# Sums over dimensions: four blocks added up by accumulating DMAs before one VectorE reduce per tile

### What does this kernel compute?

```python
def _L0_rec_ref(x, W0, W1, W2, b0, b1, b2):      # x: (2048, 39, 16)
    h = x
    outs = []
    for i, S in enumerate([128, 128, 128]):
        Fk = h.shape[1]
        Wr = Ws[i].reshape(F0, Fk, S)
        out = relu(einsum('bfd,bgd,fgs->bsd', x, h, Wr) + bs[i][None, :, None])
        if i != n_layers - 1:
            h, direct = (out[:, :S // 2], out[:, S // 2:])
        else:
            direct = out
        outs.append(direct)
    return jnp.sum(jnp.concatenate(outs, axis=1), axis=-1)   # over the 16 dimensions
...
e = jnp.stack([tbl_0[ids[:, 0]], ..., tbl_38[ids[:, 38]]], axis=1)
z = _L0_rec_ref(e, ...)
h = jnp.concatenate([z, dense_ctx], axis=1)
h = jnp.maximum(h @ W_top1 + b_top1, 0.0)
h = jnp.maximum(h @ W_top2 + b_top2, 0.0)
y = h @ W_top3
```

### What does the change do?

direct01 and direct2 of a block are no longer reduced by VectorE. DMAs issued from GpSimd's queue copy the first block's direct rows into sums01 (sums2) and add those of the next three onto them, 512 columns wide, elementwise. VectorE then sums the four dimensions once per tile. ScalarE, ahead of writing direct rows into a buffer again, waits for the DMA of the block that used it. For the last block of the kernel no DMA is used: VectorE reduces the sum of three blocks and the last block on their own and adds the two. The add of layers 0 and 1 stands after GpSimd's second p_lo of a step, that of layer 2 after its fourth.

```diff
-SUM01_AFTER = 5
+ADD01_AFTER, ADD2_AFTER = 1, 3
+SUMS_AFTER = 3
...
-        part01 = sb("part01", [P, BPT, P])
-        part2 = sb("part2", [P, BPT, P])
+        sums01 = sb("sums01", [P, COLS])
+        sums2 = sb("sums2", [P, COLS])
+        last01 = sb("last01", [P, P])
+        last2 = sb("last2", [P, P])
...
+            def add_direct01(m, r, t):
+
+                pool.wait_ge(group_read, group_index(1, m) + 1)
+                if r % BPT == 0:
+                    if r >= BPT:
+                        pool.wait_ge(z01_ready, t)
+                    pool.sem_inc(adds_begun, 1)
+                    nc.gpsimd.dma_start(sums01[:, :], direct01[:, r % 2, :]).then_inc(summed01, 16)
+                else:
+                    pool.wait_ge(summed01, m * 16)
+                    pool.sem_inc(adds_begun, 1)
+                    nc.gpsimd.dma_start(sums01[:, :], direct01[:, r % 2, :],
+                                        accum_op=ALU.add).then_inc(summed01, 16)
+
+            def add_direct2(m, r, t):
...
+                    nc.gpsimd.dma_start(sums2[:, :], direct2[:, :], accum_op=ALU.add).then_inc(summed2, 16)
...
                 for i, w in enumerate(work):
                     part_slot(*w)
+                    if i == ADD01_AFTER and r >= 1:
+                        add_direct01(n - 1, r - 1, t if r % BPT >= 1 else t - 1)
+                    if i == ADD2_AFTER and r >= 2:
+                        add_direct2(n - 2, r - 2, t if r % BPT >= 2 else t - 1)
...
-            for i in p_slots[2]:
+            for n, i in enumerate(p_slots[2]):
                 part_slot(2, BLOCKS - 1, BLOCKS - 1, i)
+                if n == ADD2_AFTER:
+                    add_direct2(BLOCKS - 2, BLOCKS - 2, TILES - 1)
...
                     if layer == 0 and r >= 2:
-                        act.wait_ge(reduced, m - 1)
+                        act.wait_ge(summed01, m * 16 - 16)
...
                     if r >= 1:
-                        act.wait_ge(parts2, m)
+                        act.wait_ge(summed2, m * 16)
...
-            def sum_block(direct, part, slot):
-                return nc.vector.tensor_reduce(
-                    part[:, slot, :], direct.rearrange("p (d b) -> p b d", d=DB), AX.X, ALU.add)
-
-            def sum_tile(part, z):
-                return nc.vector.tensor_reduce(z[:, :], part[:, :, :].rearrange("p j b -> p b j"), AX.X, ALU.add)
...
+            def sum_dims(direct, z):
+                return nc.vector.tensor_reduce(z[:, :], direct.rearrange("p (d b) -> p b d", d=DB), AX.X, ALU.add)
+
+            def sum01(m, t):
+
+                dve.wait_ge(summed01, m * 16 + 16)
+                if not (isinstance(t, int) and t == 0):
+                    dve.wait_ge(z_written, t * 32)
+                sum_dims(sums01[:, :], z01).then_inc(z01_ready, 1)
...
+            def sum_last01():
+
+                dve.wait_ge(summed01, (BLOCKS - 1) * 16)
+                dve.wait_ge(z_written, (TILES - 1) * 32)
+                sum_dims(sums01[:, :], last01).then_inc(last_parts, 1)
+                dve.wait_ge(group_read, group_index(1, BLOCKS - 1) + 1)
+                sum_dims(direct01[:, (BLOCKS - 1) % 2, :], z01).then_inc(last_parts, 1)
+                dve.wait_ge(last_parts, 2)
+                nc.vector.tensor_tensor(z01[:, :], z01[:, :], last01[:, :], ALU.add).then_inc(z01_ready, 1)
...
-                    if i == SUM01_AFTER and r >= 2:
-                        sum01(n - 1, r - 1, t if r % BPT >= 1 else t - 1)
 
                 def after_slot_of_layer2(i):
-                    if i == EARLY_SUM01_AFTER and r == 1:
-                        sum01(0, 0, 0)
+                    if i == SUMS_AFTER and r >= BPT and r % BPT == 0:
+                        sum01(n - 1, t - 1)
+                    if i == SUMS_AFTER and r >= BPT and r % BPT == 1:
+                        sum2(n - 2, t - 1)
...
                 products(1, n, r, after_slot_of_layer1)
-                if r >= 2:
-                    sum2(n - 2, r - 2, t if r % BPT >= 2 else t - 1)
...
-            sum2(BLOCKS - 2, BLOCKS - 2, TILES - 1)
-            sum01(BLOCKS - 1, BLOCKS - 1, TILES - 1)
-            sum2(BLOCKS - 1, BLOCKS - 1, TILES - 1)
+            sum_last01()
+            sum_last2()
```

More of the change, by code:

```diff
@@ L82 @@
 EARLY_READ0_AFTER = (3, 5, 5)
-EARLY_SUM01_AFTER = 3
 EARLY_EMB_AFTER = 7
 WRAP = FIELDS + (K0 - 1) * DELTAS
-assert all(KINDS[1][i] != "D" for i in (*READ0_AFTER, READ2_AFTER, READ_X_AFTER, SUM01_AFTER))
+assert all(KINDS[1][i] != "D" for i in (*READ0_AFTER, READ2_AFTER, READ_X_AFTER))
 assert all(KINDS[2][i] != "D" for i in (*READ1_AFTER, READ2_AFTER, EMB_AFTER, *FIRST_AFTER))
@@ L263, in build @@
         hidden_ready = [sem(f"hidden_ready{layer}") for layer in (1, 2)]
-        reduced = sem("reduced")
-        parts01 = sem("parts01")
-        parts2 = sem("parts2")
+        summed01 = sem("summed01")
+        summed2 = sem("summed2")
+        last_parts = sem("last_parts")
+        adds_begun = sem("adds_begun")
         z01_ready = sem("z01_ready")
@@ L487, in part_slot @@
                                         p_hi[:, at, :, :].bitcast(F32), ALU.subtract).then_inc(lo_ready, 1)
+            def add_direct01(m, r, t):
[11 more added lines that the diff above has]
+            def add_direct2(m, r, t):
+                pool.wait_ge(group_read, group_index(2, m) + 1)
+                if r % BPT == 0:
+                    if r >= BPT:
+                        pool.wait_ge(z2_ready, t)
+                    pool.sem_inc(adds_begun, 1)
+                    nc.gpsimd.dma_start(sums2[:, :], direct2[:, :]).then_inc(summed2, 16)
+                else:
+                    pool.wait_ge(summed2, m * 16)
+                    pool.sem_inc(adds_begun, 1)
+                    nc.gpsimd.dma_start(sums2[:, :], direct2[:, :], accum_op=ALU.add).then_inc(summed2, 16)
             p_slots = [[i for i in range(SLOTS[layer]) if KINDS[layer][i] == "P"] for layer in range(3)]
@@ new lines, in sum01, with sum2 @@
+            def sum01(m, t):
[3 more added lines that the diff above has]
+                sum_dims(sums01[:, :], z01).then_inc(z01_ready, 1)
+            def sum2(m, t):
+                dve.wait_ge(summed2, m * 16 + 16)
+                if not (isinstance(t, int) and t == 0):
+                    dve.wait_ge(z_written, t * 32)
+                sum_dims(sums2[:, :], z2).then_inc(z2_ready, 1)
@@ L876, in _, with sum_last2 @@
+            def sum_last2():
+                dve.wait_ge(summed2, (BLOCKS - 1) * 16)
+                sum_dims(sums2[:, :], last2).then_inc(last_parts, 1)
+                dve.wait_ge(group_read, group_index(2, BLOCKS - 1) + 1)
+                sum_dims(direct2[:, :], z2).then_inc(last_parts, 1)
+                dve.wait_ge(last_parts, 4)
+                nc.vector.tensor_tensor(z2[:, :], z2[:, :], last2[:, :], ALU.add).then_inc(z2_ready, 1)
             dve.wait_ge(gathered, 16 * FIELDS)
```

### What did one profiled run look like?

The page is one execution under the profiler, slowest core; times in us unless marked ns, Lnnn a source line. Parts: engine busy times, 40 slices in busy tenths (PEclk is TensorE's granted clock), DMA queues, the critical chain, the costliest instruction groups (busy, mean ns, idle before and its releaser), DMA issues.

```text
span 2494.7 us, 32447 instructions
## 1 busy us (share of the span) xinstructions
PE 2397.2 (96%) x8188; PEld 1521.5 (61%) x8188; DVE 2265.1 (91%) x2500; ACT 1775.6 (71%) x2445; POOL 1968.5 (79%) x1207
## 2 busy tenths in 40 slices
PE   0599999999999999999999999999999999999999
PEld 0356666666666666666666666666666666666666
DVE  0579999999999999999999999999999999999984
ACT  1567777777777777777777777777777677777764
POOL 6769798787979878797887878798787888866560
PEclk9799999999999999999999999999999999999999
DMA  2545544454544545455454545444454544544330
GB/s 63 146 107 128 129 124 126 119 138 114 127 127 121 128 119 132 117 123 134 121 128 119 134 117 124 131 121 127 119 133 117 124 131 115 128 122 124 90 94 11
DMA packets 194592, 296.36 MB, mean 119 GB/s; under 512 B 41315, under 2 KB 55907, under 8 KB 194382
## 3 DMA queue, kind: packets, MB, share of 16 engines
q1 hardware_dynamic: 174582, 290.81, 42.6%
q0 software_dynamic: 19968, 5.15, 3.3%
q10 hardware_dynamic: 8, 0.01, 0.0%
HBM read 285.98 MB, written 9.84 MB: 119 GB/s over the span
## 4 chain that ended last, share of the span: by engine, by line
PE 69%; POOL 13%; issue 8%; DVE 6%; ACT 3%; DMA 1%; SPq 0%; DVEq 0%; ACTq 0%; POOLq 0%
PE acc L998 65%; POOL p_lo L486 8%; POOL emb L475 6%; DVE prod L829 3%; ACT hid L564 2%; DVE d_lo L840 1%; DVE prod L809 1%; PE x_rep L976 1%; ACT p_hi L594 1%; ACT direct L577 0%; DVE stage L835 0%; PE hid L1047 0%; ACT d_hi L602 0%; PE acc L1063 0%; PE hid L1048 0%
## 5 line engine op out<-in xcount | busy, mean ns | idle before, releaser
L486 POOL TENSOR_TENSOR p_lo<-prod,p_hi 128x1024 fp32r<-128x1024 f32 x576 | 1368.2, 2388 | 298.4 <-ACT p_hi L594 292.8
L829 DVE TENSOR_TENSOR prod<-hid,x_copy 128x1024 f32<-128x1024 f32 x1024 | 1226.6, 1214 | 28.2 <-POOL p_lo L486 9.6
L998 PE MATMUL acc<-prod,w_sb 128*128 128x512 f32 (+1 forms) x2688 | 1229.0, 593 | 1.0 <-ACT direct L577 1.0
L998 PEld LDWEIGHTS acc<-prod,w_sb 128*128 128x128 f32 (+1 forms) x2688 | 504.3, 189 | 464.5 <-issue 425.8
L564 ACT ACTIVATE hid<-acc,b_sb 32x512 f32<-32x512 f32 x1024 | 659.7, 644 | 153.3 <-DVE prod L829 110.2
L475 POOL DMA_INDIRECT emb<-tbl_in,ids_tile x624 | 597.4, 957 | 159.2 <-issue 139.0
L594 ACT ACTIVATE p_hi<-prod 128x1024 fp32r<-128x1024 f32 x576 | 608.0, 1056 | 125.3 <-DVE prod L829 120.7
L998 PE MATMUL acc<-p_hi,w_hi 128*128 128x512 f32 x1152 | 555.2, 482 | 19.1 <-ACT direct L577 11.2
L602 ACT ACTIVATE d_hi<-stage 128x512 fp32r<-128x512 f32 x512 | 305.2, 596 | 252.0 <-DVE stage L835 246.9
L998 PE MATMUL acc<-p_hi,w_lo 128*128 128x512 f32 x1152 | 452.4, 393 | 0.0
L840 DVE TENSOR_TENSOR d_lo<-stage,d_hi 128x512 fp32r<-128x512 f32 x512 | 350.1, 684 | 79.5 <-ACT d_hi L602 79.3
(11 more groups left out here) (67 smaller groups left out, 723.8 us busy)
## 6 DMA issues: line engine op xcount, KB each, us to landing
x_copy<-x_scratch SPq DMA_DIRECT2D x1280, 128.0 KB, 3.5
x_shift<-x_scratch SPq DMA_DIRECT2D x441, 234.0 KB
emb<-tbl_in,ids_tile POOLq DMA_INDIRECT x624
x_scratch<-x_t SPq DMA_DIRECT2D x64, 78.0 KB
x_scratch<-x_t SPq DMA_DIRECT2D x64, 40.0 KB
z_scratch<-z SPq DMA_DIRECT2D x32, 64.0 KB
x_copy<-w_split_in SPq DMA_DIRECT2D x1, 1664.0 KB
x_copy<-z_scratch SPq DMA_DIRECT2D x2, 768.0 KB, 5.9
```

What stands on the lines that cost most here:

```text
L486: nc.gpsimd.tensor_tensor(p_lo[:, at, :, :], prod[:, pos, :, :], p_hi[:, at, :, :].bitcast(F32), ALU.subtract).then_inc(lo_ready, 1)
L829: nc.vector.tensor_tensor(prod[:, slot, :, :], left.unsqueeze(1).to_broadcast([P, PAIR, COLS]), x_copy[:, r % XC, pair * PAIR:(pair + 1) * ...
L998: return nc.tensor.matmul(bank, w, rhs, start=first, stop=last)
```

### How fast was the old version?

| | us |
|---|---|
| time, median of 3 (2496.3 to 2498.21) | 2496.87 |
| profiled execution: its own time | 2496.56 |
| profiled execution: span | 2494.7 |
| TensorE (PE) busy | 2397.2 (96%) |
| VectorE (DVE) busy | 2265.1 (91%) |
| GpSimd (POOL) busy | 1968.5 (79%) |
| ScalarE (ACT) busy | 1775.6 (71%) |
| DMA, software queue (GpSimd's gathers) | 3.3% of 16 engines' span |
| DMA, hardware queue | 42.6% of 16 engines' span |

### What happened to the run time?

New time over old: 1.0165, so slower.

The change makes the kernel slower: 2538.16 us (median of 4, 2536.78 to 2540.48) against 2497.36 us (median of 4), a ratio of 1.0165 with a 95% interval of 1.0151 to 1.0178. The profiled execution has a span of 2535.0 us.

A forecast was written before the change was run, and what follows sets the result against it. The prediction took TensorE to bound the kernel, in blocks of 36.34 us. To 2497 us it added 2 for the start and 1 for single waits and took off 1 for the end: 2499 us, range 2491 to 2530.

The forecast's parts named there:

- TensorE bounds the steady block at 36.34 us, so VectorE's relief shortens nothing: Steady state: TensorE's blocks follow every 36.34 us without waiting for VectorE, so taking 2.1 us per block off VectorE shortens none.
- An add costs GpSimd about 1.2 us: GpSimd's queue: an adding DMA costs about what a gather does, 0.95 us plus 0.22 us of gap.
- 9.4 us of adds fit into 13.3 us of idle time per tile, and an add would have to cost over 1.66 us to hurt: GpSimd per tile: 9.4 us of adds fit inside 13.3 us of waits for ScalarE; only adds over 1.66 us slow it.
- GpSimd falls behind by 1.4 us in three steps of four and catches up in the fourth, and the rings absorb most of it: Twelve-gather blocks: 0.9 us spare, 2.3 us of adds; the 1.4 us lag is mostly absorbed by raw-product rings and VectorE's lead.
- VectorE's new lead would absorb it: Steady blocks: VectorE, relieved to about 90% busy, gains a lead that with the rings absorbs most of GpSimd's 1.4 us lag.
- The start costs 2 us and the end gains 1: Start: two or three adds in GpSimd's chain cost about 2 us; end: fewer reduces gain about 1 us.

### Why was the prediction wrong?

The prediction was 2499 us, no change, with 2491 to 2530 us; measured were 2538.16 us. The main cause is GpSimd's occupancy. Two DMA issues per step, about 1.1 us each with their gaps, raise what GpSimd needs in a step with twelve gathers from about 35.5 us to 38.0 us, over the 36.34 us that TensorE needs. TensorE then waits for the last p_lo, the last of the nine low parts that GpSimd makes for it in a step, and such a step lasts 37.9 us. Two of the four steps of a tile pay 1.6 us in full and a third up to 1.1 us, which adds up to 41.6 us over 12 tiles (5.8 us before, behind three odd pauses of GpSimd). Shown by runs: with the adds left out and everything else of the change kept, 2496.43 us; with one add per step, 2493.45 us; with GpSimd's own elementwise adds of 1.29 us and no summing DMA at all, 2551.14 us; with all eight adds of a tile issued in its step with four gathers, 2530.48 us, and the loss moved into that step.

Point by point:

- "TensorE bounds the steady block at 36.34 us, so VectorE's relief shortens nothing": this held. With the relief alone, the adds left out, the ratio to before is 0.9997 (0.9988 to 1.0007).
- "An add costs GpSimd about 1.2 us": this held too. Its record is 0.99 us, and the step with two adds grew as two times 1.1 us and a little more for the p_lo, 2.436 us instead of 2.389 on the mean. By the Trainium skill, Perfetto Trace Analysis, section "DMA Instruction — SWDGE (GPSIMD)", such a record ends when the descriptors are made and not when the data has moved; the trace agrees, with 0.99 us of record and a median of 5.7 us from issue to landing.
- "9.4 us of adds fit into 13.3 us of idle time per tile, and an add would have to cost over 1.66 us to hurt": the sum is right and the conclusion false. After the change GpSimd was still idle for 9.2 us per tile, 8.45 us of it in one piece after the last p_lo of the step with four gathers, while TensorE's steps were 3.5 us per tile over their least. An average over a tile was used as a limit that applies step by step.
- "GpSimd falls behind by 1.4 us in three steps of four and catches up in the fourth, and the rings absorb most of it": this is the step that failed. The size per step was nearly right (1.6 us), though in two steps of four: from last p_lo to last p_lo a tile's gathers fall 12, 12, 9 and 6. But a lag is only absorbed as far as GpSimd is ahead of TensorE, and that was 1.0 to 1.4 us before the change: its last p_lo ended 27.8 to 28.2 us after a step's beginning, and TensorE waits when it ends later than 29.2 us after. With one add per step the lead shrank by 0.4 us in the first step with twelve gathers, and that step stayed at 36.34 us. With two adds the step behind GpSimd's idle time already ends with its last p_lo at 28.7 to 30.3 us, the lead is mostly or wholly used up, and the two steps with twelve gathers show their 1.6 us in full. Catching up is no repayment: TensorE has no step shorter than 36.34 us, so what it waited stays lost. The prediction gave no size for what it let be absorbed.
- "VectorE's new lead would absorb it": VectorE was indeed ahead, but its lead ends at ScalarE's p_hi; p_lo is made after it, on the queue that was late.
- "The start costs 2 us and the end gains 1": the start cost nothing. TensorE's sixth step begins at 201.95 us, against 201.93 us before, and the 4.2 us that it is less busy between 100 and 400 us are in the main the first two steps with twelve gathers, 37.95 and 37.98 us. The end, from TensorE's last step on, is 2.1 us shorter.

Spreading the gathers over the steps, 10, 10, 10, 4 and 5 in the idle stretch behind the four, with all adds kept, brought three steps of four back to 36.34 us but the kernel only to 2520.99 us. So the per-step excess accounts for what was lost there, yet removing it let another wait through. Once per tile VectorE stands still for 2.9 to 5.6 us with no releaser in the trace, where its tile loop begins again, and p_hi and p_lo then start late. The wait is in every kernel with the new VectorE program, also in the one without adds, which loses 0.2 us by it in all. In the changed kernel itself it ended at 1426.24 us while GpSimd was busy with gathers until 1430.40 us, so it was not what TensorE waited for. With the gathers spread it is: in 12 tiles of 13 the step behind it was longer than 36.34 us by the length of VectorE's wait less 1.9 to 2.3 us. With one of the two adds also moved behind the ninth p_lo of a step, the kernel took 2518.21 us, no change, and in 11 tiles the excess was the wait less 3.3 to 3.5 us: the 1.1 us gained were lost to a wait that had grown from 3.8 to 5.1 us on the mean. That is read from the traces of these kernels; no run took VectorE's wait away, and why it grew is open.

### What carries over to other kernels?

Where one engine is saturated and a second one feeds it in order, compare the feeder's need with the saturated engine's need step by step, from one last result to the next, not per loop body: idle time in a light step can't pay for an overload in a heavy one, beyond the lead that the feeder has (1.0 to 1.4 us here). A DMA issued from GpSimd is work for GpSimd, 0.99 us for an adding one here, so moving a sum from an engine with no influence on the end to one with 0.8 us of spare in its fullest step is a loss. And before moving work, test what the relief is worth by leaving the work out: here it was nothing.

### What did the runs show of the hardware?

Adding DMAs of 256 KB from SBUF to SBUF, issued every 18 us or so beside 125 GB/s of other loads, cost those loads little: x_copy landed a median of 2.9 us after its issue against 3.5 us before, and VectorE waited for x_shift 10.6 us in all between 800 and 2000 us, where it had not waited before. TensorE's waits show none of it. GpSimd's issue of an adding DMA took 0.99 us and of a copying one 0.59 us at the same size, and its own elementwise add of 128x512 took 1.29 us.

Kernels without adding DMAs in their loop had three pauses of GpSimd between two gathers, 1.8 to 6.0 us each, and TensorE lost 5.8 us behind them in the kernel before. The five kernels with adding DMAs had none of even 0.7 us after the start. The reason is open.

The smaller VectorE program waited once per pass of its loop, and the instruction queue moved more. The profile's line of that queue, of the kernel without adds:

```profile
q14 instruction: 85, 0.70, 0.1%
```

Before it was 20 packets and 0.16 MB, none of them between 348 and 2142 us, and no such wait was seen on VectorE. In the kernel without adds a packet of this queue, 8 KB, starts 2.7 to 2.9 us before each of the 13 waits, and another 2.1 to 2.2 us before VectorE goes on. One reading is a fetch at the loop's branch. The Trainium skill, Runtime: NRT & Kernel Launch, section "Instruction fetch mechanics", says that a taken branch to a target outside the current two-page window has to wait for a fetch of it. The trace agrees with that as far as it goes (65 more packets, those two among them in every pass, and waits of 2.9 to 3.8 us once per tile in the kernel without adds). Why the program before did not show it stays open.
